# Storing and reloading three of five sample chunks in two parts each, in an eight-core interaction network

### What does this kernel compute?

```python
e = jnp.stack([tbl_0[ids[:, 0]], tbl_1[ids[:, 1]], ..., tbl_31[ids[:, 31]]], axis=1)   # (1024, 32, 16)
...
xk = x0                                  # x0 = e
for W in (W0, W1, W2):                   # (32, 32, 64), (32, 64, 64), (32, 64, 64)
    xk = jax.nn.relu(jnp.einsum('bmd,bhd,mhk->bkd', x0, xk, W))
    outs.append(jnp.sum(xk, axis=2))
z = jnp.concatenate(outs, axis=1)        # (1024, 192)
...
h = jnp.concatenate([z, dense_ctx], axis=1)
h = jnp.maximum(h @ W_top1 + b_top1, 0.0)
h = jnp.maximum(h @ W_top2 + b_top2, 0.0)
y = h @ W_top3
```

### What was edited?

Each large chunk becomes two parts of 16 samples: part 0 is its first four gathers and its columns 0 to 255, part 1 the other four gathers and columns 256 to 511; the host orders the ids accordingly. Each part has its own DRAM scratch, its own two stores (half the bytes of the former ones), `x_rep` load and semaphores. The first `m_rep` load of a part brings tiles 0 to 4 (640 KB), the second tiles 5 to 7 (384 KB), where a chunk had three loads of 512, 768 and 768 KB. Layer 0's products are made by three instructions: five tiles of part 0 (1280 columns), two tiles of part 1 (512) and three tiles of part 1 (768); TensorE may begin after the second. The multiplies of VectorE and GpSimd read the two parts of a tile from two places. The gathers, their gates and the slots' order stay.

```diff
-QUARTER = [n // Q for n in COLS]
+QUARTER = COLS[0] // Q
+PARTS = [b // 16 for b in CB]
+PART = COLS[0]
+PG = 16 // Q
...
-    LOADS += [("store", _c, 0), ("x", _c, 0), ("m", _c, 0), ("m", _c, 1), ("m", _c, 2)]
+    LOADS += [("store", _c, 0, 0), ("x", _c, 0, 0), ("m", _c, 0, 0), ("store", _c, 1, 0), ("m", _c, 0, 1), ("x", _c, 1, 0), ("m", _c, 1, 0), ("m", _c, 1, 1)]
...
-    return ((0, 4), (4, T)) if c < BY_SQUARES else ((0, 2), (2, PRODUCTS), (PRODUCTS, T))
+    return ((0, 4), (4, T)) if c < BY_SQUARES else ((0, PRODUCTS), (PRODUCTS, T))
+L0_FIRST = 2
...
-x0_dram = [nc.dram_tensor(f"x0_scratch{c}", [2 * M, COLS[c]], F32).ap() for c in range(NC)]
+x0_dram = [[nc.dram_tensor(f"x0_scratch{c}_{h}", [2 * M, PART], F32).ap() for h in range(PARTS[c])] for c in range(NC)]
-m_rep = [sb(f"m_rep{c}", [128, T, COLS[c]]) for c in range(NC)]
+m_rep = [sb(f"m_rep{c}", [128, PARTS[c], T, PART]) for c in range(NC)]
...
-x0_stored = [sem(f"x0_stored{n}") for n in range(2)]
-m_in = [[sem(f"m_in{c}_{j}") for j in range(len(m_pieces(c)))] for c in range(NC)]
+x0_stored = [[[sem(f"x0_stored{c}_{h}_{n}") for n in range(2)] for h in range(PARTS[c])] for c in range(NC)]
+m_in = [[[sem(f"m_in{c}_{h}_{j}") for j in range(len(m_pieces(c)))] for h in range(PARTS[c])] for c in range(NC)]
...
-            eng.wait_ge(m_in[c][j], 16)
-def gathered_all(eng, c):
-    eng.wait_ge(gathered[c], 16 * GATHERS[c])
+            for h in range(PARTS[c]):
+                eng.wait_ge(m_in[c][h][j], 16)
+def m_at(c, t0, t1):
+    if PARTS[c] == 1:
+        return m_rep[c][:, 0, t0:t1, :].rearrange("p t (a c) -> p t a c", a=2)
+    return m_rep[c][:, :, t0:t1, :].rearrange("p a t c -> p t a c")
+def gathered_all(eng, c, h=0):
+    eng.wait_ge(gathered[c][h], 16 * PG)
...
 def _(sp):
-    def store(c):
-        gathered_all(sp, c)
+    def store(c, h):
+        gathered_all(sp, c, h)
-            row = x0_dram[c][M * again:M * again + 1, :]
+            row = x0_dram[c][h][M * again:M * again + 1, :]
-            dst = bass.AP(row.tensor, row.offset, rows + [[1, n4]])
-            sp.dma_start(dst, gath[c][:, :, :].rearrange("r g d -> r (g d)")).then_inc(x0_stored[again], 16)
-    def load_x_rep(c):
-        row = x0_dram[c][0:1, :]
-        src = bass.AP(row.tensor, row.offset, [[COLS[c], M], [0, Q], [1, COLS[c]]])
-        sp.wait_ge(x0_stored[0], 16 * (c + 1))
-        sp.dma_start(x_rep[c][:, :], src).then_inc(xrep_in[c], 16)
-    def load_m(c, j):
-        n, (t0, t1) = COLS[c], m_pieces(c)[j]
-        row = x0_dram[c][t0:t0 + 1, :]
-        src = bass.AP(row.tensor, row.offset, [[n, M], [T * n, Q], [1, (t1 - t0) * n]])
+            dst = bass.AP(row.tensor, row.offset, rows + [[1, QUARTER]])
+            sp.dma_start(dst, gath[c][:, PG * h:PG * h + PG, :].rearrange("r g d -> r (g d)")).then_inc(x0_stored[c][h][again], 16)
+    def load_x_rep(c, h):
+        row = x0_dram[c][h][0:1, :]
+        src = bass.AP(row.tensor, row.offset, [[PART, M], [0, Q], [1, PART]])
+        sp.wait_ge(x0_stored[c][h][0], 16)
+        sp.dma_start(x_rep[c][:, PART * h:PART * h + PART], src).then_inc(xrep_in[c][h], 16)
+    def load_m(c, h, j):
+        t0, t1 = m_pieces(c)[j]
+        row = x0_dram[c][h][t0:t0 + 1, :]
+        src = bass.AP(row.tensor, row.offset, [[PART, M], [T * PART, Q], [1, (t1 - t0) * PART]])
-            sp.wait_ge(x0_stored[again], 16 * (c + 1))
-        sp.dma_start(m_rep[c][:, t0:t1, :], src).then_inc(m_in[c][j], 16)
-    for step, c, j in LOADS:
+            sp.wait_ge(x0_stored[c][h][again], 16)
+        sp.dma_start(m_rep[c][:, h, t0:t1, :], src).then_inc(m_in[c][h][j], 16)
+    for step, c, h, j in LOADS:
-            store(c)
+            store(c, h)
-            load_x_rep(c)
+            load_x_rep(c, h)
-            load_m(c, j)
+            load_m(c, h, j)
...
             pool.indirect_dma_start(
-            ).then_inc(gathered[c], 16)
+            ).then_inc(gathered[c][g // PG], 16)
...
         m_loaded(pool, c, T)
-        tiles = m_rep[c][:, t:t + count, :]
-        dst = prod_pool[:, n % POOL_RING, 0:count * cols(i)].rearrange("p (t c) -> p t c", t=count)
-        nc.gpsimd.tensor_tensor(dst, tiles, rep_sb[i][:, None, :].to_broadcast(list(tiles.shape)),
+        tiles = m_at(c, t, t + count)
+        dst = prod_pool[:, n % POOL_RING, 0:count * cols(i)].rearrange("p (t a c) -> p t a c", t=count, a=2)
+        state_rep = rep_sb[i][:, :].rearrange("p (a c) -> p a c", a=2)
+        nc.gpsimd.tensor_tensor(dst, tiles, state_rep[:, None, :, :].to_broadcast(list(tiles.shape)),
...
-        t1 = m_pieces(c)[0][1]
-        dst = prod0[:, 0:PRODUCTS * COLS[c]].rearrange("p (t c) -> p t c", t=PRODUCTS)
-        dve.wait_ge(xrep_in[c], 16)
-        m_loaded(dve, c, t1)
-        multiply(dst[:, 0:t1, :], m_rep[c][:, 0:t1, :], x_rep[c][:, :]).then_inc(l0_begun, 1)
-        m_loaded(dve, c, PRODUCTS)
-        multiply(dst[:, t1:PRODUCTS, :], m_rep[c][:, t1:PRODUCTS, :], x_rep[c][:, :]).then_inc(l0_products, 1)
+        dst = prod0[:, 0:PRODUCTS * COLS[c]].rearrange("p (t a c) -> p t a c", t=PRODUCTS, a=2)
+        for h, t0, t1, signal in ((0, 0, PRODUCTS, None), (1, 0, L0_FIRST, l0_begun), (1, L0_FIRST, PRODUCTS, l0_products)):
+            dve.wait_ge(xrep_in[c][h], 16)
+            dve.wait_ge(m_in[c][h][0], 16)
+            last = multiply(dst[:, t0:t1, h, :], m_rep[c][:, h, t0:t1, :], x_rep[c][:, PART * h:PART * h + PART])
+            if signal is not None:
+                last.then_inc(signal, 1)
...
-            src = m_rep[c][:, count * u:count * u + count, :].rearrange("p t (a c) -> p t a c", a=2)
+            src = m_at(c, count * u, count * u + count)
...
         for t in range(PRODUCTS):
-            if t == m_pieces(c)[0][1]:
+            if t == L0_FIRST:
...
-by_chunk = [ids[BO[c]:BO[c] + CB[c]].reshape(Q, GATHERS[c], M).transpose((0, 2, 1) if c < BY_SQUARES else (2, 0, 1)).reshape(128, GATHERS[c])
+by_chunk = [ids[BO[c]:BO[c] + CB[c]].reshape(PARTS[c], Q, PG, M).transpose((1, 3, 0, 2) if c < BY_SQUARES else (3, 1, 0, 2)).reshape(128, GATHERS[c])
```

More of the change, by code:

```diff
@@ L52 @@
 L0_AT = {3: (0, 2), 5: (0, 3), 6: (0, 4)}
-LOADS = [("store", 0, 0), ("w2", 0, 0), ("m", 0, 0), ("m", 0, 1), ("store", 1, 0), ("m", 0, 2), ("m", 0, 3), ("m", 1, 0), ("m", 1, 1)]
+LOADS = [("store", 0, 0, 0), ("w2", 0, 0, 0), ("m", 0, 0, 0), ("m", 0, 0, 1), ("store", 1, 0, 0), ("m", 0, 0, 2), ("m", 0, 0, 3), ("m", 1, 0, 0), ("m", 1, 0, 1)]
 for _c in range(BY_SQUARES, NC):
-    LOADS += [("store", _c, 0), ("x", _c, 0), ("m", _c, 0), ("m", _c, 1), ("m", _c, 2)]
+    LOADS += [("store", _c, 0, 0), ("x", _c, 0, 0), ("m", _c, 0, 0), ("store", _c, 1, 0), ("m", _c, 0, 1), ("x", _c, 1, 0), ("m", _c, 1, 0), ("m", _c, 1, 1)]
 def m_pieces(c):
@@ L132, in build @@
         gath = [sb(f"gath{c}", [128, GATHERS[c], D]) for c in range(NC)]
-        x_blocks = [sb(f"x_blocks{c}", [128, Q, QUARTER[c]]) for c in range(BY_SQUARES)]
+        x_blocks = [sb(f"x_blocks{c}", [128, Q, QUARTER]) for c in range(BY_SQUARES)]
         xsq = [sb(f"xsq{c}", [128, COLS[c]]) for c in range(BY_SQUARES)]
         x_rep = [sb(f"x_rep{c}", [128, COLS[c]]) if c >= BY_SQUARES else None for c in range(NC)]
-        m_rep = [sb(f"m_rep{c}", [128, T, COLS[c]]) for c in range(NC)]
+        m_rep = [sb(f"m_rep{c}", [128, PARTS[c], T, PART]) for c in range(NC)]
         early1_sb = sb("early1_sb", [128, EARLY1])
@@ L194, in build @@
         diag_ready = sem("diag_ready")
-        gathered = [sem(f"gathered{c}") for c in range(NC)]
-        x0_stored = [sem(f"x0_stored{n}") for n in range(2)]
-        xrep_in = [sem(f"xrep_in{c}") for c in range(NC)]
-        m_in = [[sem(f"m_in{c}_{j}") for j in range(len(m_pieces(c)))] for c in range(NC)]
+        gathered = [[sem(f"gathered{c}_{h}") for h in range(PARTS[c])] for c in range(NC)]
+        x0_stored = [[[sem(f"x0_stored{c}_{h}_{n}") for n in range(2)] for h in range(PARTS[c])] for c in range(NC)]
+        xrep_in = [[sem(f"xrep_in{c}_{h}") for h in range(PARTS[c])] for c in range(NC)]
+        m_in = [[[sem(f"m_in{c}_{h}_{j}") for j in range(len(m_pieces(c)))] for h in range(PARTS[c])] for c in range(NC)]
         blocks_cleared = sem("blocks_cleared")
@@ L264, in _ @@
             sp.dma_start(ids_sb[:, :], ids).then_inc(ids_in, 16)
-            def store(c):
-                n, n4 = COLS[c], QUARTER[c]
-                gathered_all(sp, c)
+            def store(c, h):
+                gathered_all(sp, c, h)
                 for again in range(2):
-                    row = x0_dram[c][M * again:M * again + 1, :]
-                    by_quarter, by_feature = [n4, Q], [n, M]
+                    row = x0_dram[c][h][M * again:M * again + 1, :]
+                    by_quarter, by_feature = [QUARTER, Q], [PART, M]
```

### What did one profiled run look like?

The page is one execution under the profiler, slowest core; times in us unless marked ns, Lnnn a source line. Parts: engine busy times, 40 slices in busy tenths (PEclk is TensorE's granted clock), DMA queues, the critical chain, the costliest instruction groups (busy, mean ns, idle before and its releaser), DMA issues. The chain is left out here.

```text
span 119.6 us, 2267 instructions; the slowest of 8 cores (114.5 to 119.6 us)
## 1 busy us (share of the span) xinstructions
PE 102.2 (85%) x924; PEld 72.2 (60%) x924; DVE 77.6 (65%) x94; ACT 15.2 (13%) x39; POOL 65.9 (55%) x50
## 2 busy tenths in 40 slices
PE   4970997968498942999998999979999999999993
PEld 4960775857296921688443645645665666666791
DVE  2301006656986138929999799799999995990211
ACT  0401232400000000100001301110111011010212
POOL 0277704737473747600730681998498796993000
PEclk9999559999859996579999999999999999999999
DMA  1980481892044991239951399557000000000000
GB/s 48 310 231 10 97 267 38 193 281 79 14 118 111 245 329 56 55 96 259 250 203 44 93 190 293 219 75 282 8 3 5 0 0 0 0 16 0 0 0 3
DMA packets 6800, 13.51 MB, mean 113 GB/s; under 512 B 2147, under 2 KB 3701, under 8 KB 6790
## 3 DMA queue, kind: packets, MB, share of 16 engines
q1 hardware_dynamic: 4886, 11.34, 33.2%
q10 hardware_dynamic: 880, 1.77, 5.1%
q0 software_dynamic: 1024, 0.26, 2.8%
HBM read 12.81 MB, written 0.52 MB: 112 GB/s over the span
## 5 line engine op out<-in xcount | busy, mean ns | idle before, releaser
L415 DVE TENSOR_TENSOR prod<-m_rep,rep 128x1024 f32<-128x1024 f32 (+1 forms) x54 | 58.0, 1134 | 8.1 <-PE rep L571 4.9
L581 PE MATMUL slot_acc<-prod,w_sb 128*64 128x256 f32 (+1 forms) x528 | 53.2, 343 | 2.4 <-issue 1.6
L321 POOL DMA_INDIRECT gath<-in_tables,rows_sb x32 | 31.0, 968 | 29.8 <-ACT state L460 17.5
L581 PEld LDWEIGHTS slot_acc<-prod,w_sb 128*64 128x64 f32 x528 | 34.8, 144 | 17.6 <-DVE prod L415 5.2
L335 POOL TENSOR_TENSOR prod_pool<-m_rep,rep_sb 128x1024 f32<-128x1024 f32 x14 | 34.7, 2512 | 12.6 <-ACT rep_sb L479 10.5
L378 DVE TENSOR_TENSOR layer_prod<-m_rep,x_rep 128x1024 f32<-128x1024 f32 (+1 forms) x6 | 10.1, 1704 | 7.0 <-DMA m_rep<-x_scratch 7.0
L581 PE MATMUL slot_acc<-prod_pool,w_sb 128*64 128x256 f32 x112 | 14.5, 380 | 0.0
L558 PE MATMUL layer_acc<-layer_prod,w_sb 128*64 128x256 f32 x60 | 8.8, 436 | 4.5 <-DVE layer_prod L378 4.5
L571 PE MATMUL rep<-state,early_sb 64*128 64x256 f32 (+1 forms) x80 | 10.2, 376 | 2.5 <-ACT state L460 2.5
L581 PEld LDWEIGHTS slot_acc<-prod_pool,w_sb 128*64 128x64 f32 x112 | 8.0, 137 | 4.2 <-issue 0.3
L460 ACT ACTIVATE state<-slot_acc 128x256 f32<-128x256 f32 (+1 forms) x10 | 3.4, 342 | 55.3 <-PE slot_acc L581 49.2
(11 more groups left out here) (42 smaller groups left out, 34.9 us busy)
## 6 DMA issues: line engine op xcount, KB each, us to landing
m_rep<-x_scratch SPq DMA_DIRECT2D x6, 768.0 KB, 9.1
m_rep<-x_scratch SPq DMA_DIRECT2D x5, 512.0 KB, 6.6
m_rep<-x_scratch SPq DMA_DIRECT2D x4, 256.0 KB, 4.8
wt_sb<-in_wt SPq DMA_DIRECT2D x2, 512.0 KB
x_rep<-x_scratch SPq DMA_DIRECT2D x3, 256.0 KB, 3.6
early_sb<-in_early ACTq DMA_DIRECT2D x1, 544.0 KB, 4.0
w_sb<-in_w ACTq DMA_DIRECT2D x1, 512.0 KB
gath<-in_tables,rows_sb POOLq DMA_INDIRECT x32
```

Source lines behind the costliest of these rows:

```text
L321: pool.indirect_dma_start(out=gath[c][:, g, :], out_offset=None, in_=tables, in_offset=bass.IndirectOffsetOnAxis(ap=rows_sb[:, n:n + 1], a ...
L415: nc.vector.tensor_tensor(dst, src, state_rep, ALU.mult).then_inc(unit_ready, 1)
L581: last = nc.tensor.matmul(acc[i % 2][K * a:K * a + K, 0:h], w_sb[l][:, v, t0 + k, :], src[:, at:at + h], start=start and k == 0, stop=stop ...
```

### How fast was the old version?

| | before |
|---|---|
| median of 3 runs | 122.85 us |
| profiled execution | 121.66 us |
| span of its slowest core (6) | 119.6 us |
| spans of all cores | 114.5 to 119.6 us |
| TensorE matmul busy | 102.2 us, 85% of the span |
| VectorE busy | 77.6 us, 65% |
| GpSimd busy | 65.9 us, 55% |

### What was predicted before the run?

It took TensorE as nearly always busy from slot 4, with the kernel waiting for chunk 2's data around 40 to 54 us. Gains of 4 and 1 us, 4.5 of 5 kept, took 122.85 to 118.3 us, range 115.0 to 122.4.

### What happened to the run time?

New time over old: 1.0251, so slower.

The kernel with the change takes 124.74 us (median of 10 runs, 123.97 to 127.45) against 122.25 us of the kernel before in the same comparison (10 runs, 120.8 to 124.82): 2.5% slower, ratio 1.0251 with a 95% interval of 1.0199 to 1.0302. The profiled execution took 124.11 us, and the span of its slowest core, core 2, is 121.9 us (before: 119.6).

The account below looks back on a forecast made before the run.

Parts of the forecast that it names:

- VectorE idles for chunk 2's data between 38 and 47 us: Chunk 2's layer 0: VectorE idles 3.59 us before the first part of the products and 2.60 us before the second.
- part 0 stored at about 25.4 us: Chunk 2's first half: stored at about 25.4 us instead of 31.94, and loaded before 36.
- this half of the mechanism: Chunk 2: the first half goes early, with part 0 stored at about 25.4 us and loaded before 36.
- part 1's trip through DRAM: Chunk 2: m_rep loads still 4.15 us after the store, landing at 41 to 41.5 us against 45.37; counted as 4 us.
- a shorter wait ahead of slot 4: Before slot 4: the 2.42 us wait shrinks as TensorE begins layer 0 without a long low-clock pause; counted as 1 us.
- the wait of 0.79 us for data ahead of its second product: Chunk 4's layer 0: may add a gain of 0.79 us, counted as nothing.
- strongest way to a slower kernel: Part 1 delayed by more stores and part 0's loads, chunks 3 and 4 about 1 us late each; 125 us, slower chance 0.10.

### Why the kernel got slower, and where the prediction failed

The main cause: layer 0's products of chunk 4 are made by VectorE while GpSimd multiplies for slot 6, both engines read both inputs from SBUF, and a VectorE instruction that meets a GpSimd multiply (2.37 us alone) waits until it is done. Before, two instructions made these products in 5.05 us, one of them with such a wait (1536 columns in 3.05 us on the slowest core and 3.9 on five others, where the same shape took 1.76 us undisturbed). The change cuts them into three, and two wait: 2.85 us for 512 columns that take 0.68 alone, 3.10 us for 768 that take 0.95. Together 7.27 us, 2.2 more on every core, and all of it shows at the end: from the beginning of these products to the end of the span it was 46.1 us before and 48.3 after. On three of eight cores TensorE, which paused for 0.8 and 1.8 us meanwhile, was then granted a mean clock of 0.79 of 2.4 GHz for 8 us, in part the 1.2 GHz level, and the stretch was 49.6 us long. The metric is the slowest core; 2.2 to 3.5 us of loss fit the measured 2.5 us (124.74 against 122.25).

Two experiments show this cause. With the cut made alone in the kernel before, its loads untouched, chunk 4's products took 7.27 us and the kernel 125.77 us instead of 121.86 (ratio 1.042, 1.030 to 1.053). With the changed kernel made to hold GpSimd back until these products are done, they took 2.95 us and the kernel 121.45 us, level with before (ratio 1.001, 0.995 to 1.007). The Trainium skill, in "SBUF — State Buffer", section "Who interferes with whom", states the rule: a VectorE instruction with two SBUF inputs contends with a GpSimd instruction that reads SBUF; the ports they share are an exclusive lock, and the order of issue decides who blocks. The traces agree: the wait is nearly a whole multiply of 2.37 us, for the small product (2.17 us) as for the larger (2.15), and the slots' products, with one input in PSUM, stay at 1.21 us.

The prediction was 118.3 us, a gain of 4.5 us. Point by point:

- The prediction said that VectorE idles for chunk 2's data between 38 and 47 us. Right, but only the slowest core was read, with 6.2 us of such waits; on the eight cores it was 1.7 to 7.4 us, and on five of them under 4 us, so there were never 4 us to win. With the change the median of these waits stayed as it was (3.8 us instead of 3.9).
- It had part 0 stored at about 25.4 us. The stores came at 26.6 to 31.9 us, median 28.6, as the gathered rows landed later than it assumed; chunk 1's loads were then under way, but that they held the rows up was not tested. Still, part 0's products began 3.0 us earlier (medians 37.1 and 40.1; 2.0 us when counted from the first slot, which itself began 0.6 us earlier), so this half of the mechanism was there.
- It held that part 1's trip through DRAM would stay as long as the whole chunk's had been, with its load landing 4 us earlier, and counted 4 us for that. This step failed: part 1's store waits in one queue behind part 0's 640 KB load, the `x_rep` load follows it after 4.7 us where a store into an empty queue needed 1.5, the `m_rep` load is issued at 36.9 us instead of 34.7 (medians), and VectorE goes on 1.0 us earlier instead of 4; counted from the first slot it goes on no earlier at all (23.6 us against 23.5). The Trainium skill, "DMA: Bandwidth & Descriptors", section "Queues, rings and completion order", says that each DMA engine takes a queue's descriptors in order; the trace agrees (4.7 us against 1.5). With part 1's stores moved ahead of that load the 4.7 us became 2.8, but then part 1's own `m_rep` load stood close behind it and took 7.0 us from issue to use instead of 4.9, and chunk 2's layer 0 ended only 0.7 us earlier, counted from the first slot. So the order in the queue moves the wait about and does not remove it; whether the queue or the DMA engines as a whole set it was not settled.
- It added 1 us for a shorter wait ahead of slot 4 (2.42 us on the slowest core before), since TensorE would begin layer 0 without a long pause at a lowered clock. Of that 0.2 us came (medians of the wait 2.1 and 1.8 us): TensorE now starts layer 0 only when part 1 is there, after a pause of 5.4 us on the slowest core, and does all of it then instead of two fifths in the pause. Its granted clock was 0.50 from 45 to 51 us on that core, no better than before (0.59, then 0.50). Chunk 4's layer 0 began at 70.7 us instead of 71.2, and counted from the first slot at 51.3 instead of 51.5, so of the 4.5 us that were counted 0.2 had arrived. Four traces with the loads of the kernel after lie between 51.3 and 52.1 us, so that is no gain at all.
- Of chunk 4 it named only the wait of 0.79 us for data ahead of its second product, a possible gain that it counted as nothing, and it did not price the three product instructions that take the place of two. This missing term, 2.2 us on every core, is the step that turned the sign. The row was in front of it: 3.05 us for 1536 columns at chunk 4 beside 1.76 us for the same shape at chunk 2.
- Its strongest way to a slower kernel, at about 125 us, had part 0's loads delay part 1 in the queue and chunks 3 and 4 come late by 1 us each. The delay in the queue was there, but the time came near what was measured by luck: on no core did VectorE wait for the data of chunks 3 and 4 in the kernel after.

### What carries over to other kernels?

When a change cuts an instruction into more, look first at who runs beside each piece: if VectorE reads two SBUF tensors while GpSimd reads SBUF too, every piece can cost a whole GpSimd instruction (here 2.2 us), so fewer and longer pieces, or holding GpSimd back for a moment, are cheaper. The sign in a profile is one shape with two durations at two places, as the wait counts as busy. And a store that is to shorten a round trip waits when it is queued behind a large load, and putting it ahead gains little where the load that needs it then waits instead (here 2.1 us more). Before a gain at one place is counted, take it from all cores and from a common beginning, since the cores' starts differ by more than the gain (here 18.4 to 22.1 us in one run).

### What did the runs show of the hardware?

- VectorE and GpSimd take turns: three VectorE products and three GpSimd multiplies side by side took 7.27 and 8.8 us, apart 2.95 and 7.0 us. Two VectorE products beside the same three multiplies took 5.05 us, with columns and bytes unchanged. VectorE's products with one input in PSUM did not wait (1.21 us).
- The same two pauses of TensorE, 0.8 and 1.8 us, were followed by a lowered clock on three of eight cores and not on the others; the price was 1.3 us. One pause of 2.8 us in the same place (the cut made alone) was followed by it on five of eight cores, a pause of 0.6 us (the kernel before) on none.
- After a pair of stores of 32 KB each into an idle queue the next load was issued 1.5 us later (median of the cores); behind a 640 KB load it took 4.7 us.
